# A group norm that only collects statistics, and a selective scan in which GpSimd multiplies by B in every fourth unit: a Mamba and attention hybrid on one Trainium2 core

## The chip, the cores and the metric

One core of a Trainium2 chip runs the whole program. The metric is device time in microseconds of one execution, the median over several runs. The profile names the engines PE (matrix products), DVE (VectorE), ACT (ScalarE), POOL (GpSimd) and SP (the queue that issues most transfers). Each works off its own instructions in order and waits on semaphores for the others.

## The reference, cut to what matters

`x` is 16 x 96 x 64 x 64 in fp32. Layer 0 adds to `x` a gated convolution with a Mamba scan of 16 states per channel; layer 1 (a spectral mixer over FFTs and an MLP with rounded operands) follows and isn't touched by the change.

```python
def _gn(v, G=32, eps=1e-5):
    g = v.reshape(B_, G, C_ // G, H_, W_)
    return ((g - mean(g)) / sqrt(var(g) + eps)).reshape(v.shape)

x_in, x_gate = split(_gn(x) @ in_proj_w.T)        # 192 + 192 channels
u  = silu(depthwise_conv3x3(x_in))                # padded with zeros ('SAME')
xm, z = split(u @ m_in_proj_w.T)
xm = silu(causal_conv1d_3(xm))
dt_r, Bm, Cm = split(xm @ x_proj_w.T)             # 12, 16, 16 columns
dt = softplus(dt_r @ dt_w.T + dt_b)
h  = exp(dt * A) * h + (dt * xm) * Bm             # for each t: 192 channels x 16 states
y  = sum(h * Cm over the states) + xm * Dp
x  = x + ((y * silu(z)) @ m_out_w.T * silu(x_gate)) @ out_proj_w.T
```

## The kernel before

Five stages run one after the other: `group_norm_stage`, `scan_stage`, and three stages of layer 1. The first two are touched.

**Group norm.** For each of the 16 batches SP loads 96 channels x 4096 positions (1536 KB, line 103), DVE takes `bn_stats` of eight pieces (line 120) and one `bn_aggr` (line 124), PE averages over the three channels of a group by a small product, and after a few tiny steps DVE writes the normalised batch, with a border of zeros, into `gn_padded` (line 138). ACT's queue stores it as eight overlapping row blocks to `xn_chunks` in DRAM (line 167). Two batches are in the buffers at a time.

**Scan.** 64 runs (8 pairs of batches x 8 chunks of 512 positions) follow each other. The 2 x 192 channels of a pair make three tiles of 128 rows, and 128 x 16 states make 8 *units* per tile: a run has 24 units (`UN`, counted by `s`), each with two halves of 128 x 512. For a unit
- SP loads the rows of `dt`, each spread to 16 partitions, into `dtb` (two DMAs, line 337, `AHEAD` = 3 units early, 4 buffers, from `dt_rows` in DRAM);
- ACT computes the decay `da = exp(dt*A)` (line 575, two buffers: unit U waits for the scan of U-2), and keeps the last state column (line 560);
- PE spreads the rows of `dtx = dt*x` to 16 partitions by a product with 0/1 weights into PSUM `ps_x`, two buffers (lines 443 to 447, recorded at the helper's line 388);
- DVE multiplies `ps_x` by `b_t`, the rows of B (line 674), and runs the recurrence as a scan, `h = da*h + ps_x` (line 681, four buffers);
- POOL multiplies `h` by `c_t` into `p` (line 733, recorded at 721), and PE sums `p` over the states into `ps_y` (every second unit, lines 448 to 469).

Between the units, by `s`, each engine has the work that prepares the next run (`pre`), the convolution for the run after it (`conv`) and the tail of the last run (`post`): on PE the 3x3 convolution as 36 products (`CONV_AT`, line 390), the mixing products (`wm`, `wmo`), the 1D convolution (`cdiag`), `xpw`, `dtw`, gates; on ACT the silu and softplus pieces; on DVE `xs`, `gs`, the copy `xp` (line 703), `m` (line 708: ab+1-1) and `dtx` (line 712, 128 x 1536); on POOL the gate product `zs` (line 741) and three softplus steps of 128 x 1536, `e`, `l`, `d` (lines 746, 750, 753). An engine's program is the fixed order of `s`, and within a unit its own part of the unit comes first. A rolled loop holds two runs per turn (lines 308 to 312).

Of the kernel before, what the change touches and what calls it, by code (L numbers as in the profile page):

```python
# [4 lines left out]
F32 = mybir.dt.float32  # L5
# [48 lines left out]
def group_norm_stage(nc, x, group_mean, xn):  # L54

    CB = 512
    with ExitStack() as ctx:
# [3 lines left out]
        xg = sb("gn_x", [C, 2, L])  # L61
        padded = sb("gn_padded", [C, 2, H + 2, W + 2])
        stats = sb("gn_stats", [C, 2, L // CB, 6])
        mv = sb("gn_mv", [C, 2, 2])
        gm = sb("gn_gm", [C, 2, 1])
        dev = sb("gn_dev", [C, 2, 1])
        vv = sb("gn_vv", [C, 2, 1])
        sd = sb("gn_sd", [C, 2, 1])
        rs = sb("gn_rs", [C, 2, 1])
# [7 lines left out]
        s_load = [ctx.enter_context(nc.semaphore(f"gn_load{k}")) for k in range(2)]  # L77
        s_store = [ctx.enter_context(nc.semaphore(f"gn_store{k}")) for k in range(2)]
        pe_mean = ctx.enter_context(nc.semaphore("gn_pe_mean"))
        pe_var = ctx.enter_context(nc.semaphore("gn_pe_var"))  # L80
        act_sd = ctx.enter_context(nc.semaphore("gn_act_sd"))
        V = Steps(ctx.enter_context(nc.semaphore("gn_dve")), "stats mv gm dev vv rs norm")
        block = ctx.enter_context(nc.Block())

        xv = x.rearrange("(g b) c l -> g b c l", b=2)
        xnv = xn.rearrange("(g k) b c n -> g k b c n", k=NCH)

        def pairs(eng, batch):

            batch(0, 0)  # L90
            batch(0, 1)
            with eng.Fori(1, G) as g:
                batch(g, 0)
                batch(g, 1)

        @block.sync
        def _(sp):
            sp.dma_start(gmat[:, :], group_mean).then_inc(s_const, 16)

            def load(g, b):  # L100

                wait_step(sp, V, g * 2 + (b - 2), "norm")
                sp.dma_start(xg[:, b, :], xv[g, b]).then_inc(s_load[b], 16)

            pairs(sp, load)

        @block.gpsimd
        def _(pool):
            nc.gpsimd.memset(padded[:, :, :, :], 0.0).then_inc(s_zero, 1)
            nc.gpsimd.memset(eps[:, :], GN_EPS).then_inc(s_zero, 1)  # L110

        @block.vector
        def _(dve):
            dve.wait_ge(s_zero, 2)

            def batch(g, b):
                r = g * 2 + b
                dve.wait_ge(s_load[b], g * 16 + 16)
                for k in range(L // CB):
                    last = nc.vector.bn_stats(stats[:, b, k, :], xg[:, b, k * CB:(k + 1) * CB])  # L120
                last.then_inc(V.sem, 1)
                wait_step(dve, V, r, "stats")
                stand_apart(dve, passed)
                nc.vector.bn_aggr(mv[:, b, :], stats[:, b, :, :]).then_inc(V.sem, 1)
                dve.wait_ge(pe_mean, r + 1)
                nc.vector.tensor_copy(gm[:, b, :], ps_m[:, 0:1]).then_inc(V.sem, 1)
                wait_step(dve, V, r, "gm")
                nc.vector.tensor_tensor(dev[:, b, :], mv[:, b, 0:1], gm[:, b, :], ALU.subtract).then_inc(V.sem, 1)
                wait_step(dve, V, r, "dev")

                nc.vector.scalar_tensor_tensor(vv[:, b, :], dev[:, b, :], dev[:, b, :], mv[:, b, 1:2],
                                               ALU.mult, ALU.add).then_inc(V.sem, 1)
                dve.wait_ge(act_sd, r + 1)
                nc.vector.reciprocal(rs[:, b, :], sd[:, b, :]).then_inc(V.sem, 1)
                wait_step(dve, V, r, "rs")

                wait(dve, s_store[b], g * (16 * NCH))
                nc.vector.tensor_scalar(padded[:, b, 1:H + 1, 1:W + 1],
                                        xg[:, b, :].rearrange("c (h w) -> c h w", h=H),
                                        gm[:, b, :], rs[:, b, :], ALU.subtract, ALU.mult).then_inc(V.sem, 1)  # L140

            pairs(dve, batch)

        @block.tensor
        def _(pe):
            pe.wait_ge(s_const, 16)

            def batch(g, b):
                r = g * 2 + b
                wait_step(pe, V, r, "mv")  # L150
                nc.tensor.matmul(ps_m[:, 0:1], gmat[:, :], mv[:, b, 0:1], start=True, stop=True).then_inc(pe_mean, 1)
                wait_step(pe, V, r, "vv")
                nc.tensor.matmul(ps_v[:, 0:1], gmat[:, :], vv[:, b, :], start=True, stop=True).then_inc(pe_var, 1)

            pairs(pe, batch)

        @block.scalar
        def _(act):
            act.wait_ge(s_zero, 2)

            def batch(g, b):
                r = g * 2 + b
                act.wait_ge(pe_var, r + 1)
                nc.scalar.activation(sd[:, b, :], ps_v[:, 0:1], ACT.Sqrt, bias=eps[:, :]).then_inc(act_sd, 1)
                wait_step(act, V, r, "norm")
                for k in range(NCH):
                    act.dma_start(xnv[g, k, b],
# [1557 lines left out]
```

## Time and profile before

| | us |
|---|---|
| median of 3 runs (9333.47 to 9343.38) | 9342.61 |
| the profiled execution, its own time | 9342.01 |
| its span, first to last instruction | 9340.3 |
| group norm, up to the first load of the next stage | 207.45 |
| scan stage, first unit's product to the last scan's end | 322 to 7010 |
| stages of layer 1, the rest | about 2330 |

Busy shares of the whole span: PE 92%, DVE 84%, ACT 62%, POOL 59%; the granted TensorE clock is 0.968 of full speed on average. A busy PE isn't a PE at its peak, since records of matrix products overlap; so pace is read from the distance between starts where it matters. "Idle before" is an engine's idle time just ahead of an instruction, with what released it.

### The profile page before, as it was taken

The page shows a single profiled execution, that of the slowest core. Times are in us where ns is not written, and L with a number is a line of the kernel's source. Part 1 is how long each engine was busy: PE and PEld are TensorE (multiplying, and loading weights), DVE is VectorE, ACT ScalarE, POOL GpSimd, SP SyncE. Part 2 cuts the span into 40 slices and gives each one's busy share as a digit, 9 for nine tenths or more (in the row PEclk, how much of TensorE's full clock was granted, in tenths as well). Part 3 has the DMA queues.
Part 4 walks back from the last instruction along what each step waited for, and adds up shares of the span by engine and source line. Part 5 has one row for each costly group of instructions (what it writes and reads, how often), then busy time and mean ns, then how long its engine had stood idle before and what let it go on. Part 6 is the DMA issues. An engine that isn't in the chain of part 4 may idle for free. (4 is left out here: it accounts for less than half of the span.)

```text
span 9340.3 us, 119914 instructions
## 1 busy us (share of the span) xinstructions
PE 8565.4 (92%) x31456; PEld 3075.6 (33%) x31456; DVE 7836.0 (84%) x10019; ACT 5816.2 (62%) x9630; POOL 5548.0 (59%) x2593
## 2 busy tenths in 40 slices
PE   0999999999999999999999999999987979979998
PEld 0222222222222222222222222222223545545554
DVE  5588989888899988888889888888995757758888
ACT  0566666666666666666666666666654645546666
POOL 0467666766677666766677666766674533333333
PEclk9999999999999999999999999999978989999999
DMA  9344444444444444444444444444446875555553
GB/s 264 110 149 148 151 146 148 147 152 144 142 149 153 152 142 153 147 149 143 147 150 152 144 143 151 147 148 142 148 148 145 196 188 150 151 135 126 135 135 88
DMA packets 736741, 1391.47 MB, mean 149 GB/s; under 512 B 40929, under 2 KB 209121, under 8 KB 725698
## 3 DMA queue, kind: packets, MB, share of 16 engines
q1 hardware_dynamic: 715586, 1279.72, 45.4%
q10 hardware_dynamic: 18944, 82.78, 2.4%
q0 software_dynamic: 1792, 25.17, 0.7%
q14 instruction: 373, 3.06, 0.1%
q8 instruction: 46, 0.75, 0.0%
HBM read 1145.35 MB, written 242.16 MB: 149 GB/s over the span
## 5 line engine op out<-in xcount | busy, mean ns | idle before, releaser
L721 POOL TENSOR_TENSOR p<-h,c_t 128x1024 f32<-128x1024 f32 x1536 | 3745.5, 2443 | 2092.8 <-DVE h L681 2083.6
L681 DVE TENSOR_TENSOR_SCAN h<-da,hst,ps_x 128x512 f32<-128x512 f32 x3072 | 3753.7, 1264 | 193.4 <-ACT da L575 182.6
L575 ACT ACTIVATE da<-dtb,a_neg 128x512 f32<-128x512 f32 x3072 | 2045.0, 714 | 1046.3 <-DVE h L681 930.6
L674 DVE TENSOR_TENSOR ps_x<-ps_x,b_t 128x512 f32<-128x512 f32 x3072 | 1975.7, 689 | 422.8 <-PE ps_x L388 418.5
L388 PE MATMUL ps_x<-dtx,xsel 32*128 32x512 f32 x6144 | 1767.0, 652 | 146.9 <-DVE h L681 146.7
L388 PE MATMUL ps_pp<-xin,taps 96*128 96x512 f32 (+1 forms) x4608 | 1708.7, 609 | 39.7 <-DMA xin<-xn_chunks 39.7
L388 PEld LDWEIGHTS ps_pp<-xin,taps 96*128 96x128 f32 (+1 forms) x4608 | 559.4, 162 | 1153.5 <-issue 1067.2
L388 PEld LDWEIGHTS ps_x<-dtx,xsel 32*128 32x128 f32 x6144 | 465.9, 185 | 1399.9 <-DVE h L681 825.5
L388 PE MATMUL ps_pp<-xa,wm 128*128 128x512 f32 (+3 forms) x2048 | 748.2, 680 | 120.7 <-ACT xa L564 53.3
L388 PE MATMUL ps_y<-p,ysel 128*32 128x512 f32 x6144 | 834.7, 616 | 6.4 <-POOL p L721 6.4
L575 ACT ACT_TABLE_LOAD x441 | 565.8, 1283 | 26.1 <-DMA dtb<-dt_rows 14.2
L564 ACT ACT_TABLE_LOAD x380 | 487.5, 1283 | 117.2 <-POOL zs L721 104.1
L1195 POOL TENSOR_TENSOR b_u<-b_u,b_coef 128x384 f32<-128x384 f32 x264 | 264.1, 1000 | 478.0 <-DVE b_u L1171 478.0
L1339 POOL TENSOR_TENSOR b_out<-b_t,b_o 96x512 f32<-96x512 f32 x128 | 179.8, 1407 | 517.1 <-DVE b_o L1491 353.4
L617 ACT ACTIVATE ab<-ps_pp,cols 128x512 f32<-128x512 f32 x192 | 132.1, 688 | 559.8 <-PE ps_pp L388 559.8
L560 ACT ACTIVATE hst<-h,keepcol 128x2 f32<-128x2 f32 x1534 | 434.6, 283 | 0.0
L882 POOL TENSOR_TENSOR b_sum<-b_xt,b_dl 96x512 f32<-96x512 f32 x128 | 286.0, 2235 | 249.4 <-PE b_ps_c L975 214.1
L388 PEld LDWEIGHTS ps_pp<-xa,wm 128*128 128x128 f32 (+3 forms) x2048 | 202.3, 177 | 654.1 <-issue 354.9
L721 POOL TENSOR_TENSOR dtx<-ab,dtx 128x1536 f32<-128x1536 f32 x64 | 222.1, 3470 | 280.7 <-DVE dtx L708 280.7
L1109 ACT ACTIVATE b_q<-b_q 128x384 f32<-128x384 f32 x264 | 138.1, 523 | 369.6 <-DVE b_q L1180 369.6
L388 PE MATMUL ps_pp<-xh,cdiag 128*128 128x512 f32 x768 | 346.9, 601 | 0.0
L1171 DVE TENSOR_TENSOR b_u<-b_ps_r,b_coef 128x384 f32<-128x384 f32 x264 | 147.3, 558 | 207.9 <-PE b_ps_i L1143 207.9
(148 smaller groups left out, 11390.3 us busy)
## 6 DMA issues: line engine op xcount, KB each, us to landing
dtb<-dt_rows SPq DMA_DIRECT2D x3072, 256.0 KB
dt_rows<-dt SPq DMA_DIRECT2D x64, 768.0 KB, 3.8
b_xt<-in_x SPq DMA_DIRECT2D x32, 1536.0 KB, 12.8
b_dl<-delta_chunks SPq DMA_DIRECT2D x32, 1536.0 KB, 17.4
spectrum<-b_fa SPq DMA_DIRECT2D x128, 384.0 KB, 6.0
b_at<-spectrum SPq DMA_DIRECT2D x64, 768.0 KB, 8.9
spectrum_back<-b_dt ACTq DMA_DIRECT2D x32, 1536.0 KB, 5.1
b_dd<-spectrum_back SPq DMA_DIRECT2D x64, 768.0 KB, 13.9
```

Of the source, the lines that this page charges most:

```text
L388: return nc.tensor.matmul(out, lhsT, rhs, start=start, stop=stop)
L560: nc.scalar.mul(hst[:, 2 * sv:2 * sv + 2], h[:, sv % NH, :, TC - 1], keepcol[:, 1 - pv, :])\
L564: return nc.scalar.activation(out, in_, ACT.Silu, bias=bias)
L575: ins = nc.scalar.activation(da[:, s % 2, j, :], dtb[:, s % NDT, j, :], ACT.Exp, scale=a_neg[:, 2 * s + j:2 * s + j + 1])
L674: nc.vector.tensor_tensor(bu[:, j, :], bu[:, j, :], b_t[:, par, b, :], ALU.mult)\
L681: ins = nc.vector.tensor_tensor_scan(h[:, s % NH, j, :], da[:, s % 2, j, :], bu[:, j, :], hst[:, 2 * s + j:2 * s + j + 1], ALU.mult, ALU.add)
L721: return nc.gpsimd.tensor_tensor(out, a, b, op)
L882: nc.gpsimd.tensor_tensor(ts[:, k % 2, :].rearrange("c (a n) -> c a n", a=NJ), tokens, change, ALU.add)\
L1109: nc.scalar.activation(Q[:, m, :], Q[:, m, :], ACT.Relu)
L1171: nc.vector.tensor_tensor(U[:, m, :], ps_r[:, m, 0:N2], c1, ALU.mult).then_inc(u_done, 1)
L1195: nc.gpsimd.tensor_tensor(U[:, m, :], U[:, m, :], c3, ALU.add).then_inc(biased, 1)
L1339: nc.gpsimd.tensor_tensor(of_chunk(ot[:, :], k % NCH), by_n2(t1[:, k % 8, :]), by_n2(o16[:, k % 2, :]), ALU.add).then_inc(finished, 1)
```

## The change

**First stage.** It keeps only statistics: all batches' mean and variance are collected in `mv`, and one pair of group products and one chain of small steps at the end turn them into `rs` (1/sd) and `nb` (-mean/sd) for each channel and batch, laid out in `coef` for each run with zeros where a border row lies outside the picture. Four load buffers instead of two; no `gn_padded`, no stores to `xn_chunks`. The scan reads raw rows from `x_halo`, an input laid out as overlapping row blocks. ACT normalises each loaded block in place: six activations per run (two of 96 x 512, four of 96 x 64) at `s` = 6, with `coefcol`, which DVE copies at `s` = 0.

**Units.** Where `s % 4 == 3` (six of 24), PE makes no `ps_x` and DVE no product by B. Instead `dtx` is stored to `dx_rows` in DRAM, a DMA spreads it to `dxb` as `dtb` is spread, and POOL multiplies it by `b_t` in place, two pieces of 128 x 512, three and two units ahead. ACT writes the decay of such a unit into the free `ps_x` buffer, and the scan reads the decay from PSUM and the other operand from SBUF. Elsewhere `da` has three buffers instead of two, `p` six instead of four.

**Transfers.** A unit's two `dtb` DMAs become one of 512 KB with rows twice as long; `b_t` and `c_t` come by two DMAs instead of four. `dt` is stored in three parts.

**Around it.** `e`, `l`, `d` and `dtx` are done tile by tile (three of 128 x 512 each), `zs` of tile 1 moves to `s` = 2 of the next run, `m` goes to `xh`, the copy `xp` moves from DVE to ACT; `xpw` needs four half-size products instead of three full ones, and `dtw` contracts over 32 rows. Most `pre` and `post` steps come one unit later, the convolution runs in units 14 to 23 instead of 13 to 23. ACT loads a table with exp and ln right after each group of silu.

```diff
-def group_norm_stage(nc, x, group_mean, xn):
-    CB = 512
+def group_norm_stage(nc, x, group_mean, coef):
+    CB, NG = 512, 4
...
+                nc.vector.bn_aggr(mv[:, i, :], stats[:, i % 2, :, :]).then_inc(aggred, 1)
...
+            for part in range(3):
+                for j, src in ((0, rs), (1, nb)):
+                    nc.vector.tensor_copy(coef[:, :, :, :, part, j],
+                                          src[:, :].rearrange("c (g b) -> c g b", b=2).unsqueeze(2)
+                                          .to_broadcast([C, G, NCH, 2])).then_inc(V.sem, 1)
+            dve.wait_ge(V.sem, 6 + 6)
+            nc.vector.memset(coef[:, :, 0, :, 0, :], 0.0)
+            nc.vector.memset(coef[:, :, NCH - 1, :, 2, :], 0.0)
...
-                for k in range(NCH):
-                    act.dma_start(xnv[g, k, b],
-                                  padded[:, b, k * ROWS:k * ROWS + ROWS + 2, :].rearrange("c h w -> c (h w)"))\
-                       .then_inc(s_store[b], 16)
...
+NDX = 2
+NDA = 3
+UD, UP = 18, 6
+def by_pool(s):
+    return s % 4 == 3
...
+def before(s):
+    return s - s // 4
...
                     wait(sp, da_ready, V - (NDT - 1))
...
+                    sp.dma_start(dtb[:, sv % NDT, :, :].rearrange("p j c -> p (j c)"), spread(dt_rows, pv, tile, m))\
+                      .then_inc(dt_in[sv % NDT], 16)
+                def load_dx(V, sv, pv, i):
+                    tile, m, slot = sv // 8, sv % 8, sv // 4 % NDX
+                    wait(sp, h_ready, V - 7)
+                    stand_apart(sp, passed)
+                    wait(sp, dx_stored[tile], i * 16 + 16)
+                    stand_apart(sp, passed)
+                    sp.dma_start(dxb[:, slot, :, :].rearrange("p j c -> p (j c)"), spread(dx_rows, pv, tile, m))\
+                      .then_inc(dx_in[slot], 16)
...
+                def store_dt(i, pv, tile):
+                    wait_step(sp, PO, i, f"d{tile}")
+                    sp.dma_start(dt_rows[pv, tile].rearrange("r g c -> g r c"), dt_[:, tile, :]).then_inc(dt_stored[tile], 16)
+                def store_dx(i, pv, tile):
+                    wait_step(sp, DX, i, f"x{tile}")
+                    sp.dma_start(dx_rows[pv, tile].rearrange("r g c -> g r c"), dtx[:, tile, :]).then_inc(dx_stored[tile], 16)
...
+                            if by_pool(s + AHEAD):
+                                load_dx(U + AHEAD, s + AHEAD, par, r)
...
-                CONV_AT = [0, 0, 2, 5, 9, 12, 15, 18, 22, 26, 30, 33, 36]
+                CONV_AT = [0, 3, 6, 9, 12, 15, 18, 22, 26, 31, 36]
...
+                            if s % 8 == 0:
+                                wait_step(pe, DX, r, f"x{tile}")
+                            if not by_pool(s):
+                                wait(pe, h_ready, U - 1)
+                                for j in range(2):
+                                    row = 32 * (2 * (m % 2) + j)
+                                    ins = mm(ps_x[:, s % 2, j, :], xsel[row:row + 32, m // 2, :],
+                                             dtx[row:row + 32, tile, :], True, True)
+                                ins.then_inc(x_ready, 1)
...
+                            wait(act, dt_in[s % NDT], (r * (UN // NDT) + s // NDT) * 16 + 16)
+                            wait(act, h_ready, U - 1 if by_pool(s) else U - (NDA - 1))
                             for j in range(2):
-                                ins = nc.scalar.activation(da[:, s % 2, j, :], dtb[:, s % NDT, j, :], ACT.Exp,
+                                at = ps_x[:, s % 2, j, :] if by_pool(s) else da[:, s % NDA, j, :]
+                                ins = nc.scalar.activation(at, dtb[:, s % NDT, j, :], ACT.Exp,
...
+                            if s == 7:
...
+                                nc.scalar.activation(xp[:, :], bank_a, ACT.Copy).then_inc(AC.sem, 1)
...
+                        if conv and s == 6:
+                            act.wait_ge(xin_in[k], t * 16 + 16)
+                            act.wait_ge(coef_picked, r + 3)
+                            xrows = xin[:, par, :, :].rearrange("c b (h w) -> c b h w", w=W + 2)
+                            for b in range(2):
+                                for part, (y0, y1) in enumerate(((0, 1), (1, ROWS + 1), (ROWS + 1, ROWS + 2))):
+                                    at = xrows[:, b, y0:y1, 1:W + 1]
+                                    ins = nc.scalar.activation(at, at, ACT.Identity, bias=coefcol[:, b, part, 1:2],
+                                                               scale=coefcol[:, b, part, 0:1])
+                            ins.then_inc(x_normed, 1)
...
+                        if (pre and (s in (0, 5) or s in ZG_AT)) or (conv and s in XA_AT):
+                            nc.scalar.preload_act_table_set("natural_log_exp_and_others")
...
+                            done = r * UD + before(s)
+                            px, slot = ps_x[:, s % 2, :, :], s // 4 % NDX
+                            if by_pool(s):
+                                decay, bu = px, dxb[:, slot, :, :]
+                                wait(dve, u_pool, 2 * (r * UP + (s // 4 + 1)))
+                            else:
+                                decay, bu = da[:, s % NDA, :, :], px
+                                wait(dve, x_ready, done + 1)
+                            for j in range(0 if by_pool(s) else 2):
                                 nc.vector.tensor_tensor(bu[:, j, :], bu[:, j, :], b_t[:, par, b, :], ALU.mult)\
                                   .then_inc(u_ready, 1)
...
+                                if not by_pool(s):
+                                    wait(dve, u_ready, 2 * done + (j + 1))
                                 ins = nc.vector.tensor_tensor_scan(
-                                    h[:, s % NH, j, :], da[:, s % 2, j, :], bu[:, j, :],
+                                    h[:, s % NH, j, :], decay[:, j, :], bu[:, j, :],
...
+                        for tile, at, mine, i, pv in ((0, 17, pre, i1, nx), (1, 22, pre, i1, nx), (2, 1, S, r, par)):
+                            if s == at and mine:
+                                wait_step(dve, PO, i, f"d{tile}")
+                                wait(dve, dx_stored[tile], i * 16)
+                                nc.vector.tensor_tensor(dtx[:, tile, :], dt_[:, tile, :], xs[:, pv, tile, :],
+                                                        ALU.mult).then_inc(DX.sem, 1)
...
+                            for j in range(2):
+                                if by_pool(s + 3 - j):
+                                    v = s + 3 - j
+                                    slot, b = v // 4 % NDX, v // 8 if v < 16 else v % 2
+                                    if j == 0:
+                                        wait(pool, dx_in[slot], (r * (UP // NDX) + v // 8) * 16 + 16)
+                                    tt(dxb[:, slot, j, :], dxb[:, slot, j, :], b_t[:, par, b, :], ALU.mult)\
+                                        .then_inc(u_pool, 1)
                             wait(pool, h_ready, U + 1)
...
-                            wait(pool, y_summed, r * (UN // 2) + (s // 2 - 1))
+                            wait(pool, y_summed, r * (UN // 2) + (s // 2 - (NPR // 2 - 1)))
...
-                        for tile, at, mine in ((0, 10, S), (1, 18, S), (2, 2, post)):
+                        for tile, at, mine in ((0, 11, S), (1, 2, post), (2, 3, post)):
...
+                            for tile in {10: (0,), 14: (1,), 18: (2,)}.get(s, ()):
...
                                 wait_step(pool, AC, i1, "ln")
...
+                                tt(ab[:, tile, :], ab[:, tile, :], xh[:, tile, 0:TC], ALU.subtract).then_inc(PO.sem, 1)
+                            for tile in {14: (0,), 18: (1,), 22: (2,)}.get(s, ()):
+                                wait_step(pool, PO, i1, f"e{tile}")
+                                tt(lg[:, tile, :], lg[:, tile, :], ab[:, tile, :], ALU.add).then_inc(PO.sem, 1)
+                            for tile in {15: (0,), 19: (1,), 23: (2,)}.get(s, ()):
+                                wait_step(pool, PO, i1, f"l{tile}")
+                                tt(dt_[:, tile, :], dt_[:, tile, :], lg[:, tile, :], ALU.add).then_inc(PO.sem, 1)
...
+    with nc.sbuf_tensor("coef", [C, G, NCH, 2, 3, 2], F32) as coef:
...
+        scan_stage(nc, w["x_halo"], coef, w, dt_rows, dx_rows, bc_rows, delta)
```

## Rows read from the trace of the kernel before

**Rows 1.** Windows over the scan: stretch, busy us of each engine, clock, DMA share, GB/s.

```profile
322.00:7010.00 6688.00, 6386.99 (x22655) 1872.76 (x22654) 5977.43 (x6773) 4417.59 (x7116) 4614.08 (x1915) 0.97 0.44 147
```

**Rows 2.** Waits in the scan: engine line <- releaser: us, times, longest.

```profile
POOL p L721 <- DVE h L681: 2082.4, 1155, 19.9
...
DVE ps_x L674 <- PE ps_x L388: 404.2, 437, 2.3
...
DVE h L681 <- ACT da L575: 182.6, 195, 1.1
...
ACT L564 <- POOL zs L721: 104.1, 60, 2.2
DVE keepcol L665 <- issue: 95.0, 29, 4.3
...
ACT da L575 <- DMA dtb<-dt_rows: 37.5, 28, 4.3
```

**Rows 3.** Timeline of DVE, two units without a wait: start, us, what.

```profile
3033.33 2.44 DVE L681 TENSOR_TENSOR_SCAN h<-da,hst,ps_x 128x512 f32<-128x512 f32 x2
...
3035.69 1.27 DVE L674 TENSOR_TENSOR ps_x<-ps_x,b_t 128x512 f32<-128x512 f32 x2
...
3036.87 2.45 DVE L681 TENSOR_TENSOR_SCAN h<-da,hst,ps_x 128x512 f32<-128x512 f32 x2
```

**Rows 4.** Groups of DVE in the scan: shapes, count | busy us, mean ns | idle.

```profile
L674 DVE TENSOR_TENSOR ps_x<-ps_x,b_t 128x512 f32<-128x512 f32 x3070 | 1974.4, 689 | 408.5 <-PE ps_x L388 404.2
...
L712 DVE TENSOR_TENSOR dtx<-dt,xs 128x1536 f32<-128x1536 f32 x63 | 116.9, 1855 | 0.0
...
L703 DVE COPY xp<-ps_pp 96x512 f32<-96x512 f32 x63 | 42.6, 677 | 0.0
```

**Rows 5.** Groups of PE in the scan, shapes kept apart.

```profile
L388 PE MATMUL ps_x<-dtx,xsel 32*128 32x512 f32 x6136 | 1765.8, 652 | 146.9 <-DVE h L681 146.7
...
L388 PE MATMUL ps_pp<-xp,dtw 96*128 96x512 f32 x378 | 184.7, 596 | 3.0 <-DVE xp L703 3.0
L388 PE MATMUL ps_pp<-xs,xpw 128*96 128x512 f32 x378 | 177.4, 605 | 0.0
```

**Rows 6.** Timeline of PE: four half-size products, eight instructions.

```profile
3071.07 2.08 PE L388 MATMUL ps_pp<-zs,wmo 128*64 128x512 f32 x8
```

**Rows 7.** Groups of POOL in the scan.

```profile
L721 POOL TENSOR_TENSOR p<-h,c_t 128x1024 f32<-128x1024 f32 x1535 | 3743.2, 2443 | 2091.6 <-DVE h L681 2082.4 <-PE ps_y L388 3.2
L721 POOL TENSOR_TENSOR zs<-xs,zs 128x512 f32<-128x512 f32 x191 | 244.5, 1280 | 0.0
L721 POOL TENSOR_TENSOR dtx<-ab,dtx 128x1536 f32<-128x1536 f32 x63 | 218.7, 3471 | 0.0
```

**Rows 8.** Timeline, DVE and POOL side by side, and a POOL product alone.

```profile
3026.94 1.73 DVE L712 TENSOR_TENSOR dtx<-dt,xs 128x1536 f32<-128x1536 f32 x1
...
3027.11 3.78 POOL L721 TENSOR_TENSOR p<-h,c_t 128x1024 f32<-128x1024 f32 x1 [0.36 <-DVE h L681]
...
3032.39 2.37 POOL L721 TENSOR_TENSOR p<-h,c_t 128x1024 f32<-128x1024 f32 x1 [1.51 <-DVE h L681]
```

**Rows 9.** Groups of ACT in the scan, an activation with a column as bias.

```profile
L617 ACT ACTIVATE ab<-ps_pp,cols 128x512 f32<-128x512 f32 x189 | 130.0, 688 | 555.0 <-PE ps_pp L388 555.0
```

**Rows 10.** Timeline of the first stage (first batch) and the scan's setup.

```profile
11.11 4.84 DVE L120 BATCH_NORM_STATS2 gn_stats<-gn_x 96x6 f32<-96x512 f32 x8 [11.11 <-DMA gn_x<-in_x]
16.10 0.37 DVE L124 BATCH_NORM_AGGREGATE gn_mv<-gn_stats 96x2 f32<-96x48 f32 x1 [0.15 <-DVE gn_stats L120]
...
20.09 2.41 DVE L138 TENSOR_SCALAR gn_padded<-gn_x,gn_gm,gn_rs 96x4096 f32<-96x4096 f32 x1
...
207.45 0.32 SPq L255 DMA_DIRECT2D win<-in_win  x1
...
223.29 4.30 DVE L266 TENSOR_TENSOR taps<-taps,win 96x384 f32<-96x384 f32 x9 [24.59 <-DMA taps<-in_conv]
```

**Rows 11.** Windows while only the first two batches load (columns as in Rows 1).

```profile
2.00:5.00 3.00, 0.00 (x0) 0.00 (x0) 0.00 (x0) 0.00 (x0) 3.00 (x1) 1.00 1.01 250
```

More of the change, by code:

```diff
@@ L76, in group_norm_stage @@
         passed = ctx.enter_context(nc.semaphore("gn_passed"))
[L77 to L80, printed above, removed]
+        s_load = [ctx.enter_context(nc.semaphore(f"gn_load{k}")) for k in range(NG)]
+        taken = ctx.enter_context(nc.semaphore("gn_taken"))
+        aggred = ctx.enter_context(nc.semaphore("gn_aggred"))
+        pe_done = ctx.enter_context(nc.semaphore("gn_pe"))
         act_sd = ctx.enter_context(nc.semaphore("gn_act_sd"))
-        V = Steps(ctx.enter_context(nc.semaphore("gn_dve")), "stats mv gm dev vv rs norm")
+        V = Steps(ctx.enter_context(nc.semaphore("gn_dve")), "gm dev vv sum rs nb")
         block = ctx.enter_context(nc.Block())
[L85 to L94, printed above, removed]
         @block.sync
@@ L98, in _ @@
             sp.dma_start(gmat[:, :], group_mean).then_inc(s_const, 16)
[L100 to L105, printed above, removed]
+            for i in range(B):
+                wait(sp, taken, i - (NG - 1))
+                sp.dma_start(xg[:, i % NG, :], x[i]).then_inc(s_load[i % NG], 16)
         @block.gpsimd
         def _(pool):
-            nc.gpsimd.memset(padded[:, :, :, :], 0.0).then_inc(s_zero, 1)
             nc.gpsimd.memset(eps[:, :], GN_EPS).then_inc(s_zero, 1)
@@ L113, in _ @@
         def _(dve):
[L114 to L118, printed above, removed]
+            for i in range(B):
+                dve.wait_ge(s_load[i % NG], i // NG * 16 + 16)
+                wait(dve, aggred, i - 1)
                 for k in range(L // CB):
-                    last = nc.vector.bn_stats(stats[:, b, k, :], xg[:, b, k * CB:(k + 1) * CB])
-                last.then_inc(V.sem, 1)
-                wait_step(dve, V, r, "stats")
+                    last = nc.vector.bn_stats(stats[:, i % 2, k, :], xg[:, i % NG, k * CB:(k + 1) * CB])
+                last.then_inc(taken, 1)
+                dve.wait_ge(taken, i + 1)
@@ L365, in body @@
-                        if post and s == 10:
+                            wait(sp, bc_stored, 32 * i1 + 32)
+                            stand_apart(sp, passed)
+                            for at, row in ((b_t, 0), (c_t, NS)):
+                                sp.dma_start(at[:, 1 - par, :, :].rearrange("p b c -> p (b c)"),
+                                             bc_rows[1 - par, row:row + NS, :, :].rearrange("n b c -> n (b c)")
+                                             .unsqueeze(0).to_broadcast([8, NS, 2 * TC])).then_inc(bc_in, 16)
@@ L366, in body @@
+                        if post and s == 11:
                             wait_step(sp, ACQ, q, "ot1")
```

411 lines of the change are left out of this document (195 added, 216 removed).

## The prediction

> **What bounds the kernel now.** I read the stretch of the scan first, as it holds 6688 of 9340 us [rows 1]. PE is busy for 6387 us of it (95.5%), DVE for 5977 (89%), POOL for 4614 (69%), ACT for 4418 (66%). No engine is full, so the next view is the waits [rows 2]: DVE idles 404 us behind PE's `ps_x` and 183 us behind ACT's `da`, and 95 us at the turn of the rolled loop. POOL idles 2082 us, nearly always for the next `h`. So PE and DVE bound the scan together: PE's own program nearly fills it, and the chain scan of unit U-2, `ps_x` of U, product by B, scan costs DVE what it idles. A run takes 6688/64 = 104.5 us. The timeline of two units without a wait shows what a unit costs DVE: 3.54 us from scan to scan, of which the pair of scans is 2.36 (3035.69 less 3033.33) and the pair of products 1.18 [rows 3]. An edit thus pays only if it relieves PE and DVE both.
>
> **The first stage.** Its set-up successor starts at 207.45 us [rows 10]. In the new form it is bound by loading 16 x 1536 KB = 25.17 MB, or by DVE's statistics. While only loads ran, 250 GB/s came in at a full DMA share [rows 11]; that makes 101 us, from 2.3 us on, so the last batch is there at 103. DVE would need 16 x (16.10 + 0.37 - 11.11) = 86 us from 11.1 on, that is until 97, so the load decides. Behind the last batch come its 5.4 us, then one chain like that between the first batch's `bn_aggr` and its normalisation (20.09 - 16.10 = 4.0 us), six small copies and two memsets (2 us as an estimate from the small steps within that chain), and the change of stage, which no row shows without stores in flight and which I set at 5 us, between 0 and 10. That is 120 us: **-87 us**. The ends are -100 (statistics decide) and -70 (loads at 215 GB/s).
> The Trainium skill, "DMA: Bandwidth & Descriptors", section "Latency and other measured facts", gives 207 to 214 GB/s for tiles of 16 KiB per partition. By that the stage would save about 68 us instead of 87; the row above shows 250 here, and I take the row.
>
> The weights' setup waits 15.8 us (223.29 less 207.45) [rows 10]. Its largest load halves, but the first chunk must now be normalised before its convolution (about 2.6 us, below). I take 0, with 6 us either way.
>
> **PE in the scan.** It loses the `ps_x` pair in 6 of 24 units: 1765.8/4 = 441 us [rows 5]. `xpw` goes from 177.4 us to 63 runs x 2.08 us, the row of four half-size products [rows 6]: -46. `dtw` on 32 rows lets the products of two tiles run side by side, two groups at half of 2.08 and a little each: about 134 of 184.7 us, -51. Convolution and mixing keep their counts. PE falls to 6387 - 538 = 5849 us.
>
> **DVE in the scan.** Six units lose their product: a quarter of 1974.4 us = -494 [rows 4]. The copy `xp` leaves: -43. `dtx` in three pieces of 0.689 instead of 1.855 us: +14. The small coefficient copy: +9. DVE falls to 5463 us. The scans of those units read the decay from PSUM and the rest from SBUF, the mirror of now. No row shows that form. The products that read PSUM and SBUF are within 0.03 us of each other, so I take 0, at most 0.03 x 12 x 64 = 23 us either way.
>
> **What is added, and what covers it.** POOL gets 12 products of 128 x 512 per run, 1.280 us each by `zs` [rows 7]: 983 us, and the softplus steps in nine pieces cost 9 x 1.28 instead of about 3 x 3.47: +72. POOL comes to 5671 us. Its cover is its 2082 us of waiting for `h` [rows 2]. The second product for unit v stands behind `p` of unit v-3, so it is done at the earliest 2.44 + 1.28 = 3.7 us after the scan of v-3; DVE wants it two units, 7.1 us, after that scan, so POOL may lag by 3.4 us. POOL's thickest stretch is steps 14 to 19: six `p`, six softplus pieces and two products make 24.9 us, where the forecast's pace leaves 6 x 4.08 = 24.5 us. I set 0.5 us per run, **+32 us**. The bounds are 0 and all 12 products on the path (983 us).
> `zs` of tile 1 now stands right before that of tile 2 in POOL's steps 2 and 3. ACT's silu of `xs` waits for tile 2's already (104 us in the scan, rows 2), so one more product of 1.28 us delays it and, through `xs2`, PE's products in steps 6 and 7: 64 x 1.28 = **+82 us**. The bounds are 0 and 164.
> ACT gets the copy `xp` and six activations: two of 512 columns at 0.69 like the copy [rows 9] and four of an eighth of the columns, at most that and taken at 0.3, together 3.3 us per run, 209 us, ahead of the decays of units 7 and 8. ACT has 34% to spare. Against it stands the third `da` buffer, which lets ACT run a unit further ahead outside the six units. I set both at 0; the bounds are -183 us (every wait for `da` gone, rows 2) and +209.
> The new waits on SP stand ahead of later `dtb` loads: for `dx` tiles in steps 22, 0 and 5, for `d` in steps 19, 23 and 3. ACT waits only 37.5 us for `dtb` now [rows 2], so 3 units of lead suffice; SP issues fewer DMAs than before. I take 0; the price if it fails is the last rival.
>
> **A rule that speaks of this.** POOL's product takes 2.37 us alone but 3.78 beside `dtx` on DVE, whose two operands both lie in SBUF [rows 8]; beside scans and products with one operand in PSUM it stays at 2.37 [rows 3, 8]. So the six units' scans, with the decay in PSUM, should leave POOL alone.
> The Trainium skill, "Trainium Architecture — The Big Picture", section "What this means for kernel authors", says that DVE and GpSimd share a port by an exclusive lock. The row agrees for two SBUF operands; if the lock held for the mirrored scans too, POOL would lose 6 x 2.36 = 14 us per run, which no row here shows.
>
> **The sum.** If PE's own idle time in the scan (301 us) stayed, the scan would take 5849 + 301 = 6150 us, -538. DVE's loss of 514 is nearly as large, so neither keeps the other from gaining. With +82 and +32 the scan changes by -424 us (6.6 per run), to 6264. PE would be busy 93%, POOL 91%, DVE 87%. The stages of layer 1 don't change. 9342.0 (this execution; the median is 9342.6) - 424 - 87 = **8831 us**.
>
> **The rivals.**
> 1. POOL sets the pace. At 91% in a fixed order, it has extra steps in five of six groups of four units. If each makes the next POOL unit late by half a product (0.64 us) or by a whole one, that is 3.2 or 6.4 us per run instead of 0.5: 8831 + 173 = **9004**, or up to 9209. For it: three engines near 90% with 4 buffers of `h`. Against it: `p` gets two more buffers, and PE may wait one unit longer for it.
> The Trainium skill, "GPSIMD Engine Reference", section "Engine selection", advises VectorE for elementwise work with two inputs, as GpSimd is about twice as slow. The rows agree (1.280 against 0.689); by that rule the moved products cost 12 x 0.59 = 7.1 us per run more than they free, which hurts only where POOL has no cover.
> 2. The waits go as well. Deeper `da` removes the 183 us and the `zs` term is hidden: scan -538 - 100 or more, **8610**. Against it: PE's floor of 5849 leaves little.
> 3. The scan gains nothing, since another chain (ACT's silu, PE, ACT again in steps 1 to 9) sets its pace: only the first stage, **9255**. Against it: DVE's waits for ACT are 183 us in all, and PE idles 301.
> 4. Slower: `dxb` comes late. Its row goes DVE, DRAM, SP's queue behind a `dtb` load and behind waits for POOL's `d` and DVE's `dtx`, and POOL stands in order before it, with the next `p` behind. POOL then holds `h`, and DVE stops. The scan gains 8.4 us per run without it and the first stage 1.4, so from (8.4 + 1.4)/6 = 1.6 us lost per POOL unit on the change is a loss. At 2.5 us: 6 x 2.5 - 9.8 = 5.2 us per run, 9342 + 333 = **9675**.
>
> **How the numbers follow.** Forecast 50%, with 8700 to 8920 of its own; rival 1 23%, rival 2 10%, rival 3 8%, rival 4 7%, and 2% for about no change. A measurement of this kernel tells about 0.2% (19 us) from nothing. Faster: 50 + 23 + 10 + 8 = 91%, within 0.2%: 2%, slower 7%. The range from 8600 to 9110 takes in rivals 1 (but for its end) and 2 and the terms' bounds; rivals 3 and 4 and the tail of 1 are the 2 in 10 left out.
>
> **What would show it.** The next stage's first load at about 120 us; a run of about 98 us in the scan; `ps_x` on PE down to 4608 instructions; POOL's waits for `h` down from 2082 to some 600 us. Waits of DVE for POOL's products of some 200 us or more, or of POOL for `dxb`, would be rivals 1 and 4; a scan that still takes 6688 us with more idle time on PE and DVE would be rival 3. I am wrong above all if three engines near 90% in fixed orders cost much more than the 1.8 us per run that I set for their new waits.

## The result and the profile after

The changed kernel takes **10325 us** (median of 4, 10255 to 10483), the kernel before 9339 beside it: a ratio of 1.103, 95% interval 1.098 to 1.109. The forecast was 8831, so the direction was wrong too. The profiled execution, with a span of 10480.7 us, is the slowest of the four, and the ratio is that of the other three.

The first stage did what was expected: the set-up of the scan issues its first load here, against 207.45 before [rows 10] (timeline):

```profile
124.63 0.31 SPq L240 DMA_DIRECT2D xa<-in_win  x1
```

The loss lies in the scan. The same window as [rows 1], then the waits as in [rows 2] and the groups as in [rows 4] and [rows 7], all of after:

```profile
322.00:7010.00 6688.00, 5549.02 (x18085) 1547.50 (x18085) 4771.02 (x5137) 3912.96 (x6361) 4548.05 (x2568) 0.88 0.50 155
```

```profile
POOL dxb L779 <- DMA dxb<-dx_rows: 2081.6, 313, 14.8
...
ACT da L606 <- DMA dtb<-dt_rows: 1571.0, 405, 13.8
...
DVE h L743 <- POOL dxb L779: 933.6, 208, 8.7
...
PE ps_x L414 <- DVE h L743: 849.8, 317, 8.8
...
DVE h L743 <- ACT da L606: 656.8, 294, 8.1
...
POOL p L779 <- DVE h L743: 49.4, 49, 6.0
```

```profile
L779 POOL TENSOR_TENSOR p<-h,c_t 128x1024 f32<-128x1024 f32 x1284 | 3001.2, 2348 | 49.6 <-DVE h L743 49.4
...
L779 POOL TENSOR_TENSOR dxb<-dxb,b_t 128x512 f32<-128x512 f32 x641 | 817.3, 1275 | 2081.7 <-DMA dxb<-dx_rows 2081.6
...
L743 DVE TENSOR_TENSOR_SCAN h<-ps_x,hst,dxb 128x512 f32<-128x512 f32 x642 | 788.2, 1269 | 1042.0 <-POOL dxb L779 933.6 <-ACT da L606 55.1 <-ACT hst L590 45.7
```

No engine is near its limit any more: PE 83% where it was 95.5%, DVE 71%, POOL 68%. POOL's 2082 us of waiting for `h` are now 2082 us of waiting for a load, and ACT, which waited 37.5 us for `dtb`, waits 1571. Both are transfers of SP's queue. From the number of scans in 5000 us (two per unit, 24 units per run) a run takes 124.7 us, against 104.8 before and 98 forecast.

So the next view is the DMA queue. For each kernel its row between 1000 and 6000 us (packets, MB, share of 16 engines); first before, then after:

```profile
q1 hardware_dynamic: 380635, 738.15, 43.8%
```

```profile
q1 hardware_dynamic: 226847, 777.42, 49.8%
```

And in 40 slices of the 100 us from 3000 on (tenths of the 16 engines), again before, then after:

```profile
DMA  5555545028555577555555551005553023075555
```

```profile
DMA  2535552427454554545555555454555555555955
```

Before, the share is mostly 5 tenths while loads run, and falls to 0 to 3 between. After, it stands at 4 or 5 most of the time, and at 0 nowhere; single slices of 7 to 9 in both show that not every transfer of the queue is held to half. The share of 0.44 in [rows 1], which I had passed over, was most of a ceiling of 0.50. The rows of 5000 us give a bound. Before, the queue needs 0.438 x 16 x 5000 / 738.15 = 47.5 us of one engine per MB, after 0.498 x 16 x 5000 / 777.42 = 51.2. A run moves 15.5 MB before and 19.4 after. On eight engines that takes 15.5 x 47.5 / 8 = 92 us of a run's 104.8 before, and 19.4 x 51.2 / 8 = 124 us of 124.7 after: the whole run. This holds for the scan alone; a stage of layer 1 has a share of 0.86 (before, columns as in [rows 1]):

```profile
7200.00:7400.00 200.00, 200.00 (x1008) 105.44 (x1000) 153.69 (x200) 138.58 (x226) 110.70 (x51) 1.00 0.86 199
```

The rows of the whole program, before and then after, show the 250 MB more:

```profile
q1 hardware_dynamic: 715586, 1279.72, 45.4%
```

```profile
q1 hardware_dynamic: 565122, 1529.84, 50.3%
```

### The profile page after: what moved, and what is told of

It reads as the page before. It is cut to its first block and busy times, and to the rows that moved or that the text cites. A ratio compares the mean times of both kernels' runs of the same rounds, so it can differ in the third digit from the quotient of the medians.

```text
span 10480.7 us, 119850 instructions
## 1 busy us (share of the span) xinstructions
PE 8716.9 (83%) x30116; PEld 3011.6 (29%) x30116; DVE 7506.4 (72%) x9313; ACT 6051.7 (58%) x10074; POOL 6354.0 (61%) x3744
## 5 line engine op out<-in xcount | busy, mean ns | idle before, releaser
L779 POOL TENSOR_TENSOR p<-h,c_t 128x1024 f32<-128x1024 f32 x1536 | 3591.1, 2349 | 60.3 <-DVE h L743 57.9
L743 DVE TENSOR_TENSOR_SCAN h<-da,hst,ps_x 128x512 f32<-128x512 f32 x2304 | 2815.5, 1263 | 694.5 <-ACT da L606 691.5
L606 ACT ACTIVATE da<-dtb,a_neg 128x512 f32<-128x512 f32 x2304 | 1535.4, 715 | 1869.4 <-DMA dtb<-dt_rows 1819.9
L779 POOL TENSOR_TENSOR dxb<-dxb,b_t 128x512 f32<-128x512 f32 x768 | 980.5, 1277 | 2445.0 <-DMA dxb<-dx_rows 2440.1
L414 PE MATMUL ps_x<-dtx,xsel 32*128 32x512 f32 x4608 | 1519.0, 715 | 1014.5 <-DVE h L743 1013.9
L414 PE MATMUL ps_pp<-xin,taps 96*128 96x512 f32 (+1 forms) x4608 | 1901.9, 676 | 29.0 <-ACT xin L692 29.0
L743 DVE TENSOR_TENSOR_SCAN h<-ps_x,hst,dxb 128x512 f32<-128x512 f32 x768 | 942.9, 1269 | 1198.0 <-POOL dxb L779 1076.0
L735 DVE TENSOR_TENSOR ps_x<-ps_x,b_t 128x512 f32<-128x512 f32 x2304 | 1476.5, 686 | 187.0 <-PE ps_x L414 181.0
L606 ACT ACTIVATE ps_x<-dtb,a_neg 128x512 f32<-128x512 f32 x768 | 497.1, 679 | 373.9 <-DMA dtb<-dt_rows 263.9
L414 PE MATMUL ps_pp<-zs,wmo 128*64 128x512 f32 (+3 forms) x768 | 336.0, 705 | 184.3 <-ACT xs L594 180.7
```

Source lines behind the costliest of these rows:

```text
L414: return nc.tensor.matmul(out, lhsT, rhs, start=start, stop=stop)
L606: ins = nc.scalar.activation(at, dtb[:, s % NDT, j, :], ACT.Exp, scale=a_neg[:, 2 * s + j:2 * s + j + 1])
L735: nc.vector.tensor_tensor(bu[:, j, :], bu[:, j, :], b_t[:, par, b, :], ALU.mult)\
L743: ins = nc.vector.tensor_tensor_scan(h[:, s % NH, j, :], decay[:, j, :], bu[:, j, :], hst[:, 2 * s + j:2 * s + j + 1], ALU.mult, ALU.add)
L779: return nc.gpsimd.tensor_tensor(out, a, b, op)
```

## The experiments

Theory A: the loads of `dtb`, `dxb`, B and C, whose pattern has 8 as its outer dimension, use half of the engines; the change's 250 MB more and its longer rows fill that half. (A row here is one contiguous piece of DRAM, 2 KB before and 4 KB after.) Rivals: the units of POOL cost the time (their order, or `dxb` alone), or the rows do.

**1. Loads over sixteen engines.** The pattern gets 16 as outer dimension; the selection tables follow the new order of partitions.

```
-  at.rearrange("r j c -> r (j c)").unsqueeze(1).to_broadcast([8, NS, 2 * TC])
+  at.rearrange("r j c -> r (j c)").unsqueeze(0).to_broadcast([NS, 8, 2 * TC])
   (B and C: unsqueeze(0), [8, NS, 2 * TC] -> unsqueeze(1), [NS, 8, 2 * TC])
```

> The changed kernel, with one thing turned: the loads that spread rows to partitions (dtb, dxb, b_t, c_t) have the 16 copies or states as their outer dimension instead of the 8 rows or copies, and the tables xsel, ysel and a_log are reordered to match. Nothing is left out. Theory A (the scan waits for the transfer queue, which serves these loads with half of the 16 DMA engines: the DMA share stands at 0.50 in every part of the scan, and POOL waits 1882 us for dxb and ACT 1642 us for dtb between 1000 and 7000 us): the waits fall under 200 us each and the time to 8800 to 9000 us. Theory B (the long rows of 4 KB are slow: 193 ns per packet against 93): the waits fall by less, the time stays over 9500. Theory C (the loads are issued too late, since SP stands at waits for stores and for POOL): the time stays near 10300. Theory D (POOL or the new order of steps sets the pace): near 10300 with POOL busy.

Measured: 9172 us (9123 to 9192), 0.981 [0.978, 0.985] of before. 1153 us are gone, POOL's wait for `dxb` falls to 293 us in 5000, and the queue's row there is

```profile
q1 hardware_dynamic: 285170, 934.92, 70.1%
```

More than half of the sixteen. The packets' own records say the same: between 1000 and 6000 us, exactly eight packets of 4 KB are under way in the changed kernel for 52% of the time and more than ten for 0.1%; in run 1 it is more than ten for 55%. The cause that theory A names is shown. Its numbers missed: 9172 is above its 8800 to 9000, the wait for `dxb` above its 200, and some 340 us to the forecast remain.

**2. Short rows, eight engines.** The merging alone is undone: two loads of 2 KB rows for each of `dtb` and `dxb`, four for B and C.

```
-  sp.dma_start(dtb[:, sv % NDT, :, :]..., spread(dt_rows, pv, tile, m))
+  for j in range(2):
+      sp.dma_start(dtb[:, sv % NDT, j, :], spread(dt_rows, pv, tile, m, j))
```

> The changed kernel with the merging of transfers undone: dtb and dxb come as two loads of 2 KB rows each, b_t and c_t as four. Nothing is left out. Theory A: a run moves about 18 MB; before, the same kind of queue moved 15.0 MB per 100 us at 93 ns per packet with a sixth of the time empty, so it can pass 18 MB in about 100 to 105 us: 9100 to 9300 us, with waits for dxb left. Theory B: all of the loss comes from the long rows, so 8800 to 8950. Theory C and D: near 10300.

Measured: 9512 us, 1.019 [1.016, 1.021], a miss: neither theory A's 9100 to 9300 nor B's 8800 to 8950. Merging thus costs 813 us on eight engines, and the rest of the loss stays. The share is the same ceiling, but more gets through it, 892.84 MB against 777.42:

```profile
q1 hardware_dynamic: 460975, 892.84, 49.6%
```

That is 0.496 x 80000 / 892.84 = 44 us of one engine per MB, against 51 with rows of 4 KB. A run's 19.4 MB still take 19.4 x 44 / 8 = 107 us, more than the 98 of the forecast.

**3. No units on POOL, eight engines.** DVE makes all products; nothing of `dt*x` is stored or loaded.

```
-UD, UP = 18, 6            +UD, UP = 24, 0
-    return s % 4 == 3     +    return False
```

> The changed kernel without POOL's units: PE spreads and DVE multiplies in all 24 units, and there are no stores to dx_rows and no loads of dxb; everything else of the change stays. Nothing is left out. Theory A: the transfers of a run fall from about 18 to 13.5 MB, some 93 to 100 us of the queue, so the scan is about as long as before: 9150 to 9400 us. Theory B: the rows stay long, so still over 9500. Theory D, in the form that the new order is to blame: near 10300; in the form that POOL is: about 9250.

Measured: 9399 us, 1.006 [1.004, 1.008]: as expected. Without the extra traffic the rest still doesn't gain, as ACT waits 844 us in 5000 for `dtb`.

**4. The kernel before, over sixteen engines.** The edit of run 1 on `before`.

> The kernel before with the outer dimension of the loads dtb, b_t and c_t turned as in e1, tables reordered to match. Nothing is left out. Theory A: before, ACT waits only 37.5 us for dtb in the whole scan, so freeing the queue gives nothing: within 0.4% of 9340 us. Were the queue a bound before as well, it would be faster by 1% or more.

Measured: 9249 us, 0.990 [0.989, 0.992]. A miss of the 0.4%, and close to the second case, in which the queue is a bound already: it cost 90 us before the change, though ACT showed only 37.5 us of waiting for it.

**5. No units on POOL, sixteen engines.** The edits of runs 1 and 3.

> The changed kernel with loads spread over sixteen engines and without the units of POOL: DVE makes all 24 products again, nothing of dt*x is stored or loaded. With the queue free, this is what the rest of the change (first stage, normalisation on ACT, xpw, dtw, da, p, zs) brings by itself. Reference points: the kernel before with sixteen engines took 9249 us, the changed one with sixteen engines 9172. Theory P (the moved products are worth something once the queue is free): the first stage gives 83 us, smaller products of PE up to 97, so 9249 - 83 - 97 = 9070 at best, 9170 if the zs term and the slow DVE steps eat the 97; P wants the run above 9172 by 50 us or more, so 9220 to 9300, because DVE is back at 89% and PE has its 441 us again. Rival Q (moving six products to POOL is worth nothing by itself, because DVE then waits for POOL elsewhere, as in dt*x at 2.27 us apiece instead of 0.69): 9100 to 9180, at or below the version with the units on POOL.

Measured: 9096 us (9090 to 9104), 0.975 [0.973, 0.976]. Rival Q comes nearest (9100 to 9180): with the queue free, the units on POOL still cost 76 us instead of bringing some 400. Groups of DVE between 1000 and 6000 us show one large difference in duration, first with the units (run 1), then without:

```profile
L769 DVE TENSOR_TENSOR dtx<-dt,xs 128x512 f32<-128x512 f32 x144 | 327.0, 2271 | 0.0
```

```profile
L760 DVE TENSOR_TENSOR dtx<-dt,xs 128x512 f32<-128x512 f32 x147 | 98.0, 667 | 0.0
```

The same instruction takes 2271 ns instead of 667. One of them in run 1, with the timeline of DVE and then of POOL:

```profile
3043.77 5.06 DVE L769 TENSOR_TENSOR dtx<-dt,xs 128x512 f32<-128x512 f32 x1
```

```profile
3042.40 4.65 POOL L779 TENSOR_TENSOR p<-h,c_t 128x1024 f32<-128x1024 f32 x2
3047.02 1.25 POOL L779 TENSOR_TENSOR lg<-lg,ab 128x512 f32<-128x512 f32 x1
3051.28 2.35 POOL L779 TENSOR_TENSOR p<-h,c_t 128x1024 f32<-128x1024 f32 x1 [3.00 <-DVE h L743]
```

DVE's product starts at 3043.77 while POOL has three instructions in a row; POOL pauses at 3048.27, and DVE ends at 3048.83, 0.56 us later. DVE was held until POOL paused. It isn't a wait for a result: `dtx` needs the step `d`, and the `lg` that ends before it is the step `l`. Of run 1's 144 products in this window, 70 take over 1.3 us. All 70 end 0.55 us after a POOL instruction does, one that began before them or stands in a row with such a one: in 41 cases the third in a row, with a pause behind it, in 29 the first, with POOL going on. What decides between the two no run shows. Theory L: this hold is the second cause. Rival M: POOL's pace decides, and the stall only shows it.

**6. dt*x on POOL, sixteen engines.** DVE's three products move to POOL, at the same steps.

```
-  nc.vector.tensor_tensor(dtx[:, tile, :], dt_[:, tile, :], xs[:, pv, tile, :], ALU.mult)
+  tt(dtx[:, tile, :], dt_[:, tile, :], xs[:, pv, tile, :], ALU.mult)     # on POOL
```

> The changed kernel with sixteen engines, and the three products dt*x of a run made by POOL at the same places instead of by DVE. In the trace of the version before this edit DVE needs 2.27 us on average for each (0.66 at the least, 6.4 at the most; the long ones last until POOL has no more work in a row), 6.8 us per run, 437 us in 64 runs. Theory L (DVE is held off from SBUF while POOL works, and this is the term of the sum that failed beside the queue): DVE loses 6.8 us per run, POOL gets 3 x 1.28 = 3.8; 9172 - 200 to - 400 = 8770 to 8970. Rival M (DVE isn't what the run waits for; POOL at 83% plus 4% is): between -60 and +100, 9110 to 9270.

Measured: 9216 us (9206 to 9221), as rival M said. But the group of DVE's small copy shows why; it took 348 ns in run 1:

```profile
L715 DVE COPY coefcol<-coef 96x12 f32 x48 | 304.9, 6352 | 107.8 <-issue 107.8
```

A copy of 12 columns takes 6.35 us: the hold had moved to this copy, which goes from SBUF to SBUF too. All 48 end 0.03 us after a POOL instruction, 24 of them after six in a row.

**7. dxb two units earlier, sixteen engines.**

```
-  if by_pool(s + AHEAD): load_dx(U + AHEAD, s + AHEAD, par, r)
+  for v in ((3, 5) if s == 0 else (s + 5,)):
+      if v < UN and by_pool(v): load_dx(r * UN + v, v, par, r)
```

> The changed kernel with sixteen engines, and each load of dxb issued two units earlier (the buffer has been free since then). POOL waited 293 us for dxb in 5000 us (about 390 us in the scan). Theory D (this wait is on the path): those waits fall under 60 us in 5000, and the time by 100 to 390 us, 8780 to 9070. Rival N (POOL only waits later, for h of the unit, since PE and DVE set the pace): the waits move to h and the time stays within 60 us of 9172.

Measured: 9189 us (9156 to 9208). The wait fell from 293 to 12.5 us, the time didn't: POOL waits for `h` instead (run 1, then this run). Rival N holds.

```profile
POOL p L779 <- DVE h L743: 514.8, 346, 4.3
```

```profile
POOL p L780 <- DVE h L744: 811.3, 492, 3.6
```

**8. Four edits together, sixteen engines.** Those of runs 6 (steps 16, 20, 23) and 7, the softplus scratch in three pieces, and `zs` of tile 1 in step 21 of its own run.

> The changed kernel with sixteen engines and four edits: dt*x on POOL right behind its d (steps 16, 20, 23), dxb loaded two units earlier, the scratch of the softplus written by DVE in three pieces of 512 instead of one with gaps between rows (1.73 us, before 0.94), and zs of tile 1 made in step 21 of its own run instead of beside that of tile 2 (ACT waited 4.7 us per run for it). If the terms of the forecast hold once these four are gone: 8831 less up to 82 us of the zs term, so 8700 to 8850. If POOL, at about 87%, now sets the pace: 8900 to 9100. If the two single edits bring nothing, neither does this: 9100 to 9200.

Measured: 9312 us, 0.998 [0.997, 0.999], worse than any case I had named. The pieces of the scratch, which were meant to be faster, take 3 x 1.13 instead of 1.73 us per run: two of three take 0.41 us, and one is held to 2.57, until 0.29 us after the end of a `p`. The copy takes 5.45 us. How much of the 140 us above run 1 these two make, no run shows.

**9. No DVE instruction left that POOL can hold, sixteen engines.** Run 6, with the two small copies of step 0 on ACT.

```
-  nc.vector.tensor_copy(coefcol..., coef_v[:, t, k, :])
+  nc.scalar.activation(coefcol..., coef_v[:, t, k, :], ACT.Copy)
   (keepcol in the same way)
```

> The changed kernel with sixteen engines, dt*x on POOL, and the two small copies of step 0 (coefcol, keepcol) on ACT. With dt*x on POOL alone, the coefcol copy of 12 columns on DVE grew from 0.35 to 6.35 us on average: the wait went to the next DVE instruction that moves from SBUF to SBUF. Now DVE has none left in the loop but the scratch of the softplus, at a constant 1.73 us. Theory L (DVE is held off until POOL pauses, and the run waits for it): DVE loses 6.35 us per run, 406 in 64 runs; with most of it on the path 9216 - 200 to - 400 = 8815 to 9015, and the mean of no DVE line but the scans stands over 2 us. Rival M (POOL's pace decides, the stall is only where it shows): DVE waits for POOL or PE elsewhere, 9150 to 9260.

Measured: **8975 us** (8974 to 8976), 0.961 [0.960, 0.963]. Two tiny copies moved, and 241 us are gone; rival M can't explain that, since POOL has as much to do per run as in run 6 (89 us) and is only busier, 4428 us in 5000 against 4255 (run 6, then this run):

```profile
1000.00:6000.00 5000.00, 4503.43 (x16158) 1273.05 (x16156) 4351.64 (x4448) 3475.82 (x5687) 4255.29 (x2443) 0.95 0.70 186
```

```profile
1000.00:6000.00 5000.00, 4660.84 (x16858) 1334.19 (x16854) 4221.85 (x4536) 3630.12 (x6032) 4428.04 (x2544) 0.96 0.73 193
```

**10. zs of tile 1 in step 20, no units on POOL, sixteen engines.** Run 5, with one edit.

```
-  ((0, 11, S), (1, 2, post), (2, 3, post))
+  ((0, 11, S), (1, 20, S), (2, 3, post))
```

> The changed kernel with sixteen engines, without the units of POOL, and zs of tile 1 made in step 20 of its own run instead of step 2 of the next, right ahead of that of tile 2. In the version without this edit (9096 us) ACT waited 271 us in 5000 for zs (5.5 us per run), while the zs term of the forecast was 1.28 us per run. If the wait is on the path: -64 x 1.3 to -64 x 3 us, 8900 to 9010. If ACT's wait is covered (PE is at 96%): 9060 to 9110.

Measured: 9094 us against 9096, the number of the second case but not its reason: the wait itself stayed, 264 us in 5000 against 271. So `zs` of tile 1 ahead of tile 2's costs this version nothing; whether ACT's wait is on the path, this run can't tell.

**11. Run 9 with the edits of run 7 and `zs` of tile 1 in step 21.**

> The version with sixteen engines, dt*x on POOL and the small copies on ACT, and with it dxb loaded two units earlier and zs of tile 1 in step 21 of its own run: every wait that the runs have shown beside the queue is taken away. Theory L: the terms of the forecast hold, 8700 to 8850. Rival M (POOL in its fixed order sets the pace): no gain over the version without the last two edits, and no version with the units on POOL gets below the 9096 us of the one without them.

Measured: **8927 us** (8922 to 8928), 0.956 [0.954, 0.958], the best of all, 4.4% below the kernel before. `dxb` loaded earlier (or `zs`; this run doesn't part them) is worth 48 us once the hold is gone. `dxb` is the likelier of the two: POOL's wait for it falls from 229 us in 5000 to nothing, ACT's wait for `zs` only from 273 to 244. Neither theory had the number: L's 8850 wasn't reached, M's 9096 was beaten by 169. A run takes 99.6 us.

**12. Short rows, sixteen engines.** Run 1 with the edit of run 2.

> The changed kernel with sixteen engines and rows of 2 KB (two loads for each of dtb and dxb, four for B and C) instead of 4 KB. On eight engines short rows took 813 us less than long ones (9512 against 10325). If long rows cost only where the queue is the bound: within 60 us of 9172. If a long row costs more engine time in itself and that still matters at a share of 0.70: 9000 to 9110. If the twice as many loads on SP cost more than they give: 9200 to 9350.

Measured: 9196 us (9177 to 9199) against 9172 (9123 to 9192), within the 60 us of the first case. Long rows cost time on eight engines and none here, although they cost engine time here too, 60 us per MB (run 1) against 54.

**13. Eight engines, with the edits of run 9.** Only the second cause is taken away.

> The changed kernel as it is, on eight engines with rows of 4 KB, with only the second cause taken away: dt*x on POOL, the two small copies on ACT. With sixteen engines the two edits together gave 197 us (9172 to 8975). If the two causes are one behind the other (the queue hides the port: POOL sits waiting for dxb, so it leaves DVE alone, dt*x 0.96 us there), this run gives under 60 us: 10265 to 10340. If they add up, 10100 to 10160. If the path through POOL for dt*x makes the late dxb later still, it is above 10340.

Measured: 10401 us (10349 to 10457) against 10325 (10255 to 10483): no gain. The causes don't add up. The number lies above 10340, in the third case, but the two spreads overlap, so a loss through POOL isn't shown. That the full queue hides the hold fits the changed kernel's trace: POOL waits there for `dxb`, and `dtx` takes 0.96 us on average and the small copy 1.7, less than in runs 1 and 6 though more than undisturbed (0.67 and 0.17, run 5).

## Why the prediction was wrong

**The step that failed** is the last paragraph of "What is added, and what covers it": "ACT waits only 37.5 us for `dtb` now [rows 2], so 3 units of lead suffice; SP issues fewer DMAs than before. I take 0". What the runs showed in its place is a full queue: ACT waits 1571 us for `dtb`, POOL 2082 for `dxb`, and 1153 us go with sixteen engines (run 1). That step counted instructions of the queue and their lead, not the bytes and what carries them. Lead doesn't help against a lack of throughput, and fewer, longer loads made it worse (813 us, run 2). The right sum could be made from before's trace: `dx` adds 384 loads of 512 KB and 192 stores of 256 KB, 3.9 MB per run; at before's 47.5 us of one engine per MB, 19.4 MB on eight engines take 115 us, where the forecast had 98 for a run. What was missing was the ceiling, and the tenths of the DMA row, stopping at 5 for most loads, show it. My own [rows 11], with a share of 1.01 for another load, showed that this kernel can go to 1, which made me read 0.44 as room.

The Trainium skill, "DMA: Bandwidth & Descriptors", sections "Why a DMA increments its semaphore by 16 and not by 1" and "Rules for kernel authors", says that the outermost dimension of the two patterns sets how many engines a DMA uses, and that a leading broadcast of fewer than 16 copies confines it to so many. Runs 1 and 4 agree: 8 as outer dimension stops at a share of 0.50, 16 goes to 0.70 and 0.58.

**The second term that failed** is "`dtx` in three pieces of 0.689": +14 us. With the queue free it is 2.27 us apiece, 3 x 1.58 = 4.7 us per run or 300 us; run 9, which takes it off DVE and the small copies with it, is 197 us below run 1. I had seen in [rows 8] how one DVE product with two SBUF operands and POOL collide, but priced POOL's side only. There, with POOL at 69%, POOL lost 1.4 us and DVE none (1.73, its median); at 83% (run 1) POOL has up to three instructions in a row, and DVE often waits for all of them. The scratch, whose rows now have gaps, also costs 1.73 instead of 0.94 us: 51 us more that the sum hadn't.

The Trainium skill, "SBUF — State Buffer", section "SBUF: two separate sides", says that whichever starts first of a DVE instruction with two SBUF inputs or in a two-port mode and a GpSimd instruction keeps the port to its end, and the other is blocked. By that one would expect a hold of one POOL instruction. Run 1's trace agrees in 29 of the 70 long products; in the other 41 the hold goes over three in a row, and the mean of 6.35 us in run 6 is longer than any single POOL instruction there (2.42 at most). The measurement decides: POOL can keep DVE out over several.

**Right**: the first stage (-83 measured, -87 forecast); POOL's product (1.275 us, forecast 1.280); the scan with its decay in PSUM (1.269 against 1.263 us, forecast 0 more); PE's smaller products (`xpw` 2.15 us per run, forecast 2.08; `dtw` 2.2, forecast 2.1); that the scan leaves POOL alone (`p` 2348 ns, before 2443). **Too high**: `zs` at +82 (0 in run 10, which has no units on POOL; with them no run measures it alone).

**Of the rivals**, rival 4 named the chain (`dxb` late, POOL holds `h`, DVE stops), its place and its sign. At 9675 it was too small, since it let only `dxb` be late and not every load, and at 7% too unlikely, as I had weighed a delay and not a queue that is full. Rival 1's shape, a POOL in the way of others, came as the hold of DVE and not as a late product.

**How the 1494 us split**, in this order: sixteen engines 1153, the hold 197, `dxb` earlier and `zs` 48, and 96 left between 8927 and 8831. Of these, the scratch may account for some 51 by its duration; that, and the other 45, no run showed. The split flatters the forecast, since sixteen engines help the kernel before as well: against that kernel on sixteen engines (run 4) the change with all edits brings 9249 - 8927 = 322 us of the 511 forecast, and 189 stay open. The units on POOL, forecast to free 441 us on PE and 494 on DVE, are worth some 9096 - 8927 = 169 us with these causes gone; the two versions also differ in who makes `dt*x` and the small copies.

## What to carry to other kernels

Read the DMA share against the share at which it stands still while loads run, not against 1: bytes times the engine time per MB, divided by the engines that the pattern uses, is a bound of its own, and a change that adds traffic is priced with it first. Work moved to POOL was paid here by DVE instructions that go from SBUF to SBUF, even a copy of 12 columns, and removing one handed the wait to another (run 6) until the last was gone (run 9). Not all are alike: the scratch with gaps between its rows took 1.73 us in runs 1, 6 and 9. So list them all, and look at each one's longest duration, not only its mean. A wait that an edit removes proves nothing until the time moves (runs 6 and 7).

## What the runs showed of the hardware

- On eight engines, rows of 4 KB carry less than rows of 2 KB at the same share: 51 against 44 us of one engine per MB, 156 against 179 GB/s. On sixteen it is 60 against 54.
- A DVE copy of 96 x 12 took 0.17 us on average in run 5 and 6.35 us in run 6, by what POOL was doing. Not held in run 6 were DVE's scans (1.26 us), its products with an operand in PSUM (0.69 at the mean, 0.70 at most) and the scratch with gaps (1.73).
- Where PE idles more in the scan, its granted clock is lower. It was 0.97 of the full 2.4 GHz in [rows 1], with PE busy 95.5%, and 0.88 in after's row for that window, with PE busy 83%, a mean of stretches at 2.4 and at 1.2 GHz; a `ps_x` product took 709 ns on average instead of 652. In run 9, with PE busy 93%, the clock is 0.96 and `ps_x` is back at 649. No run parts the clock from the stalls.
